# Attention and feed-forward block on eight cores: prologue in half periods, and four accumulator banks shared by contexts and filler

**Profile.** How to read it: one execution, slowest core, us unless ns; L and a number is a source line. 1 busy time by engine, 2 the same in 40 slices (tenths; PEclk the granted TensorE clock), 3 DMA queues, 4 the chain that set the end, 5 groups by cost and what they waited for, 6 DMA issues and landing times.

```text
span 2430.3 us, 46541 instructions; the slowest of 8 cores (2425.5 to 2430.3 us)
## 1 busy us (share of the span) xinstructions
PE 2251.2 (93%) x16384; PEld 1113.4 (46%) x16384; DVE 1029.8 (42%) x2088; ACT 1238.7 (51%) x1450; POOL 105.9 (4%) x199
## 2 busy tenths in 40 slices
PE   3557999989999999999898999999999999999998
PEld 2334545545554555544443444444444444444444
DVE  3445556475757658585742122221312113221322
ACT  3446989979898998989896101011110101111110
POOL 0001000000000000000000000000101000000000
PEclk9779999999999999999999999999999999999999
DMA  6323201212112030300043647565655656565553
GB/s 177 100 68 55 45 8 32 38 34 49 25 34 43 19 62 12 60 13 6 10 95 104 177 147 212 152 204 152 199 158 156 202 152 204 146 210 153 170 153 104
DMA packets 117308, 251.64 MB, mean 104 GB/s; under 512 B 14688, under 2 KB 25568, under 8 KB 114784
## 3 DMA queue, kind: packets, MB, share of 16 engines
q1 hardware_dynamic: 101376, 181.03, 25.7%
q0 software_dynamic: 15712, 67.65, 12.1%
HBM read 250.72 MB, written 44.04 MB: 121 GB/s over the span
## 4 chain that ended last, share of the span: by engine, by line
PE 80%; ACT 6%; DVE 5%; issue 5%; DMA 3%; SPq 0%; DVEq 0%; ACTq 0%; POOLq 0%
PE CC L546 18%; PE SS L688 13%; PE FF L546 10%; PE SS L625 8%; PE FF L702 7%; PE SS L702 7%; PE CC L688 6%; PE FF L688 6%; ACT PR L774 4%; PE SS L715 2%; PE CC L715 2%; DMA lnx<-wsc 2%; ACT xnT L740 1%; ACT lnx L733 1%; DVE nrm L816 1%
## 5 line engine op out<-in xcount | busy, mean ns | idle before, releaser
L774 ACT ACTIVATE PR<-SS 128x1024 bf16<-128x1024 f32 (+1 forms) x1088 | 1009.5, 1005 | 102.9 <-PE SS L625 93.8
L546 PE MATMUL CC<-PR,VT 64*128 64x512 bf16 (+3 forms) x3456 | 491.9, 361 | 32.6 <-DVE nrm L816 15.6
L625 PE MATMUL SS<-QK 64*128 64x512 bf16 (+3 forms) x2304 | 421.9, 361 | 19.3 <-ACT PR L774 12.5
L688 PE MATMUL SS<-xnT,lnx 128*128 128x512 bf16 x1536 | 339.5, 379 | 2.8 <-DMA lnx<-wsc 2.8
L546 PE MATMUL FF<-xnT,wqk 64*128 64x512 bf16 x1792 | 290.4, 376 | 5.1 <-PE FF L546 3.0
L546 PEld LDWEIGHTS CC<-PR,VT 64*128 64x128 bf16 x3456 | 179.8, 94 | 177.8 <-issue 108.4
L688 PEld LDWEIGHTS SS<-xnT,lnx 128*128 128x128 bf16 x1536 | 150.1, 98 | 184.5 <-issue 3.8
L702 PE MATMUL FF<-lnx,QK 128*128 128x512 bf16 x768 | 228.4, 379 | 0.0
L702 PE MATMUL SS<-lnx,QK 128*128 128x512 bf16 x768 | 228.4, 379 | 0.0
L625 PEld LDWEIGHTS SS<-QK 64*128 64x128 bf16 x2304 | 135.7, 94 | 192.4 <-issue 138.6
L797 ACT ACTIVATE rsc<-FF 128x512 bf16<-128x512 f32 x32 | 17.4, 594 | 374.1 <-PE FF L702 374.1
(11 more groups left out here) (96 smaller groups left out, 1843.9 us busy)
## 6 DMA issues: line engine op xcount, KB each, us to landing
lnx<-wsc SPq DMA_DIRECT2D x576, 256.0 KB, 2.7
wsc<-wf_l POOLq DMA_DIRECT2D x72, 256.0 KB, 3.9
VT<-x POOLq DMA_DIRECT2D x32, 512.0 KB, 9.7
out<-VT POOLq DMA_DIRECT2D x56, 256.0 KB, 3.6
lnx<-x SPq DMA_DIRECT2D x17, 512.0 KB, 5.4
ctx_d<-cbs SPq DMA_DIRECT2D x64, 128.0 KB, 1.9
VT<-x SPq DMA_DIRECT2D x15, 512.0 KB, 5.6
wqk<-ctx_d POOLq DMA_DIRECT2D x4, 1024.0 KB, 14.2
```

Of the source, the lines that this page charges most:

```text
L546: return pe.matmul(out, w[r], x[r], start=start, stop=stop, skip_group_check=True, tile_position=(64 * h, 0))
L625: mm = pe.matmul(Sl[(s + 1) % 2][:, h * 512 + off:h * 512 + off + w], Ks[g % 2][64 * h:64 * h + 64, j * 128:(j + 1) * 128], q[64 * h:64 * ...
L688: mm = pe.matmul(b, W[n % NW][:, d * 128:(d + 1) * 128], xnT3[:, d, t * 512:(t + 1) * 512], start=(d == 0), stop=(d == NDC - 1), skip_grou ...
L774: act.activation(P3[s % 10][:, :, 0:w], Sl3[s % 2][:, :, 0:w], AF.Exp, scale=0.125).then_inc(s_exp, 1)
```

**Starting point.**

| what | value |
|---|---|
| median of 3 runs | 2433.16 us |
| the profiled execution: its time, its span | 2432.51 us, 2430.3 us |
| spans of the eight cores | 2425.5 to 2430.3 us |
| mean granted TensorE clock of the cores | 0.980 to 0.982 |
| TensorE matmul busy | 2251.2 us (93% of the span) |
| ScalarE busy, VectorE busy | 1238.7 us (51%), 1029.8 us (42%) |
| chain that ended last | PE 80%, ACT 6%, DVE 5%, issue 5%, DMA 3% |

**Task.**

```python
xn = _layernorm(x, axis=-1)
q, k, v = xn @ Wq.T + bq, xn @ Wk.T + bk, xn @ Wv.T + bv   # split into 16 heads of 64
q, k = _apply_rope(q), _apply_rope(k)
scores = where(causal, q @ k.T / 8, -inf)                  # S = 4096
s = (softmax(scores) @ v) @ Wo.T + bo
h = silu(xn @ wg.T) * (xn @ wu.T)                          # wg, wu, wd: integers / 127
g = silu(h @ wd.T)
out = x + s * g
```

**Modification.** The prologue runs in 16 periods of two row tiles. x has 12 buffers in place of 6 (five lie in PR, the probabilities' space, one in nrm) and the normalized tile 4 in place of 3. Each engine's prologue order is staggered by whole periods; VectorE moves one transposed tile in four (before, ScalarE moved all). The biased queries and keys are written where the rope then works in place. Only the ropes of four token tiles remain in the prologue, behind its loop; those of tiles 4 to 6, and P and V of the last tile, move into attention's plan. The tables come after all of x. In attention CC and FF are two pairs of banks that contexts and filler both use: the plan gives a query tile the pair that it expects to be free first, and filler the other. VectorE's ropes and normalizations are ordered by deadline.

```diff
+NROPED = 4
+CROSS = 230
+HOLD = 12
...
-            f += more[0] + [("P", 0, tt, 0)] + more[1] + [("V", 0, tt, 0)]
+            f += more[0] + ([("P", 0, tt, 0)] if tt + 1 < nIT else []) + more[1]
+            f += [("V", 0, tt, 0)] if tt + 1 < nIT else []
         self.npre = len(f)
+        f += [("P", 0, nIT - 1, 0), ("V", 0, nIT - 1, 0)]
...
+            if g == 0:
+                due[kind, g, tt, 0], early[kind, g, tt, 0] = 6 if kind == "P" else 8, -1
+            elif kind == "V":
                 used = [g_old for g_old in range(2 * g) for v in (2 * g, 2 * g + 1) if VSLOT[g_old] == VSLOT[v]]
                 early[kind, g, tt, 0] = max([self.last_step(g_old, nIT - 1) + 7 for g_old in used] + [-1])
                 begin, end = max(early[kind, g, tt, 0], self.first[2 * g - 2, 0]), self.first[2 * g, 0] - 8
-                due[kind, g, tt, 0] = begin + (tt + 1) * (end - begin) // nIT - 20
+                due[kind, g, tt, 0] = begin + (tt + 1) * (end - begin) // nIT
...
+        free, cpair, fpair, ready = [0.0, 0.0], 0, 1, 0.0
+        self.pair_of, self.fill_pair = {0: 0}, {}
...
-                            c_at = max(c_at, c_free)
+                            c_at = max(c_at, free[cpair])
...
-                f_at = max(f_free, pe) if fi < len(self.due) and self.early[fi] <= s else None
+                f_at = None
+                if fi < len(self.due) and self.early[fi] <= s:
+                    if units:
+                        f_at = max(ready, pe)
+                    elif rest.get(pi, HOLD) >= HOLD or self.due[fi] <= s:
+                        f_at = max(free[1 - cpair], pe)
...
+                            free[cpair] = pe + evict_c
+                            if not units and free[1 - cpair] < free[cpair]:
+                                cpair = 1 - cpair
+                            self.pair_of[G + 1] = cpair
...
+                    if not units:
+                        fpair = 1 - cpair
+                        self.fill_pair[self.npre + fi] = fpair
...
+        for tt in range(NROPED, self.nIT - 1):
+            n, end = self.at["P", 0, tt, 0], self.first[0, tt] - 4
+            arrive += [(end - 20, end, n, "Q"), (end - 20, end, n, "K")]
...
+                if not now:
+                    now = min(waiting, key=lambda a: (a[1], a[2], a[3] != "Q"))
+                    waiting.remove(now)
...
-        xl = ([lnx[:, i * 2048:(i + 1) * 2048].bitcast(F32) for i in range(3)]
-              + [Vs[2][:, i * 2048:(i + 1) * 2048].bitcast(F32) for i in range(3)])
-        xnb = [lnx[:, 6144 + i * 1024:6144 + (i + 1) * 1024] for i in range(3)]
+        xl = [buf[:, i * 2048:(i + 1) * 2048].bitcast(F32)
+              for buf, n in ((lnx, 3), (Vs[2], 3), (PR, 5), (nrm, 1)) for i in range(n)]
+        xnb = [lnx[:, 6144 + i * 1024:6144 + (i + 1) * 1024] for i in range(3)] + [cbs]
+        NX = 12
...
-        pre = [FF, SS[:, 0:1024], SS[:, 1024:2048], CC]
+        pair = [CC, FF]
+        pre = [SS[:, 0:1024], FF, SS[:, 1024:2048], CC]
...
+        def pair_free(pe, kind, n):
+
+            before = plan.used_before[kind, n]
+            if before is None:
+                k = 3 if (plan.pair_of if kind == "C" else plan.fill_pair)[n] == 0 else 1
+                pe.wait_ge(s_pev[k], 2 * len(range(k, NPRE, 4)))
+            elif before[0] == "C":
+                pe.wait_ge(s_cev, 2 * before[1] + 2)
+            else:
+                pe.wait_ge(s_fev, 2 * (before[1] - NPRE) + 2)
...
-                    if rt >= 6:
-                        sp.wait_ge(s_xnb, rt - 5)
-                    sp.dma_start(out=xl[rt % 6], in_=xin[rt * 128:(rt + 1) * 128, :]).then_inc(s_x[rt % 6], 16)
+                    if rt >= NX:
+                        sp.wait_ge(s_xnb, rt - NX + 1)
+                    sp.dma_start(out=xl[rt % NX], in_=xin[rt * 128:(rt + 1) * 128, :]).then_inc(s_x[rt % NX], 16)
...
-                load_tables(0)
                 load_bias(0)
                 for rt in range(4, nRT):
                     load_x(rt)
-                    if rt % 4 == 3:
-                        load_tables(rt // 4)
+                for tt in range(nIT):
+                    load_tables(tt)
...
-                            both = FF
-                            if n > NPRE:
-                                pe.wait_ge(s_fev, 2 * (n - NPRE))
+                            both = pair[plan.fill_pair[n]]
+                            pair_free(pe, "F", n)
...
-                        if first and G > 0:
-                            pe.wait_ge(s_cev, 2 * G)
+                        if first:
+                            pair_free(pe, "C", G)
+                        both = pair[plan.pair_of[G]]
...
-                    if rt >= 3:
-                        act.wait_ge(s_fill, tokens_done(rt - 3))
-                    act.activation(xnb[rt % 3], xl[rt % 6], AF.Identity, bias=lnbi[:, rt:rt + 1],
+                    if rt >= 4:
+                        act.wait_ge(s_fill, tokens_done(rt - 4))
+                    act.activation(xnb[rt % 4], xl[rt % NX], AF.Identity, bias=lnbi[:, rt:rt + 1],
                                    scale=lnsc[:, rt:rt + 1]).then_inc(s_xnb, 1)
...
-                    act.activation(qe[1], pre[n % 4][:, 512:1024], AF.Identity, bias=bks[:, 0:1]).then_inc(s_pev[n % 4], 1)
-
-                for u in range(nIT + 1):
-                    if u < nIT:
-                        scale(4 * u)
-                        norm(4 * u)
-                        norm(4 * u + 1)
-                    if u > 0:
-                        tokens_evict(4 * u - 2)
-                        tokens_evict(4 * u - 1)
-                    if u < nIT:
-                        scale(4 * u + 2)
-                        norm(4 * u + 2)
-                        norm(4 * u + 3)
-                        tokens_evict(4 * u)
-                        tokens_evict(4 * u + 1)
-                    if u > 0:
-                        if u == 1:
+                    act.activation(Ks[0][:, tt * 512:tt * 512 + 512], pre[n % 4][:, 512:1024], AF.Identity,
+                                   bias=bks[:, 0:1]).then_inc(s_pev[n % 4], 1)
+
+                for q in range(2 * nIT + 2):
+                    if q < 2 * nIT:
+                        scale(2 * q)
+                    if 1 <= q <= 2 * nIT:
+                        norm(2 * q - 2)
+                        norm(2 * q - 1)
+                    if q >= 2:
+                        tokens_evict(2 * q - 4)
+                        if q % 2 == 0:
+                            tokens_evict(2 * q - 3)
+                    if q >= 5 and q % 2 == 1:
+                        if q == 5:
                             act.wait_ge(s_small, 48)
-                        keys_evict(u - 1)
+                        keys_evict((q - 5) // 2)
...
-                    dve.tensor_scalar(qe[0], pre[n % 4][:, 0:512], bqs[:, 0:1], None, ALU.add).then_inc(s_pev[n % 4], 1)
-
-                for u in range(nIT + 2):
-                    if u < nIT:
-                        ln_stats(4 * u)
-                        ln_stats(4 * u + 1)
-                    if u > 1:
-                        n = plan.at["V", 0, u - 2, 0]
+                    dve.tensor_scalar(Qs[tt], pre[n % 4][:, 0:512], bqs[:, 0:1], None, ALU.add).then_inc(s_pev[n % 4], 1)
+
+                def tokens_evict(rt):
+                    n = plan.at["T", 0, rt // 4, rt % 4 // 2]
+                    dve.wait_ge(s_fill, tokens_done(rt))
+                    b = pre[n % 4][:, rt % 2 * 512:rt % 2 * 512 + 512].bitcast(BF16)
+                    dve.tensor_copy(xnT4[:, :, rt, :], b.rearrange("p (a c) -> p a c", a=NDC, c=128)).then_inc(s_pev[n % 4], 1)
+
+                for q in range(2 * nIT + 4):
+                    if q < 2 * nIT:
+                        ln_stats(2 * q)
+                        ln_stats(2 * q + 1)
+                    if 1 <= q <= 2 * nIT:
+                        ln_shift(2 * q - 2)
+                    if q >= 4 and q % 2 == 0:
+                        tokens_evict(2 * q - 5)
+                    if q >= 6 and q % 2 == 0:
+                        queries_evict((q - 6) // 2)
+                    if q >= 7 and q % 2 == 1:
+                        n = plan.at["V", 0, (q - 7) // 2, 0]
                         dve.wait_ge(s_fill, 2 * n + 2)
                         values_evict(n, pre[n % 4], s_pev[n % 4])
-                    if u < nIT:
-                        ln_shift(4 * u)
-                        ln_stats(4 * u + 2)
-                        ln_stats(4 * u + 3)
-                    if 0 < u <= nIT:
-                        queries_evict(u - 1)
-                    if u < nIT:
-                        ln_shift(4 * u + 2)
-                    if 0 < u <= nIT:
-                        n = plan.at["P", 0, u - 1, 0]
+                    if q >= 2 * nIT:
+                        n = plan.at["P", 0, q - 2 * nIT, 0]
```

More of the change, by code:

```diff
@@ L130, in _order @@
         self.at = {k: n for n, k in enumerate(f)}
[L131 to L135, removed]
     def _columns(self, s):
```

(102 more changed lines are left out.)

35 lines of the change are left out of this document (12 added, 23 removed).

**After the run.** Faster: a run takes 3.8% less time than it did.

The changed kernel takes 2341.5 us (median; before 2433.2 us): the ratio to the kernel before is 0.962, with an interval of 0.960 to 0.964. That is 91.6 us less.

A forecast was written before the change was run, and what follows sets the result against it. The prediction took TensorE, at 94 us, as the prologue's longest engine: 76 us saved there, less 10 and 5 given back in attention, plus 10 from shared pairs, makes 71, from 2433.2 to about 2362 us (8 in 10: 2332 to 2394).

The forecast's parts named there:

- The prologue is a ring of waiting engines: Prologue: engines wait on one another, TensorE 49.0 us for one normalization; work of later periods between waits saves 76 us.
- TensorE becomes the longest engine: Prologue after the change: TensorE needs 94 us, VectorE about 76, ScalarE 67.
- Start and imperfect overlap: Prologue: 20 us of start and some 15 us of overlap and first ropes; attention starts near 129 us, not 205.
- x up to twelve tiles ahead: Prologue: x is requested up to twelve tiles ahead; no separate size given.
- P and V of the last tile and some ropes: Attention: the moved 10 us of TensorE work return, and 16 us of ropes in the first tiles may cost 5 more.
- Shared pairs end 10 us of waits on context evictions: Attention: shared bank pairs end much of TensorE's 17.9 us of waits on context evictions, counted as 10 us.
- The strongest way to the other side: Attention: filler and contexts block each other, TensorE falls from 94% to 87% busy, 80 us longer, 2440 us; slower: 0.04.

**Why the prediction was right, and what it sized wrongly.**

The forecast was 2362 us (2332 to 2394); the kernel took 2341.5, 91.6 us less than before where 71 had been forecast. The main cause is the prologue's new order: with the engines' old order put back and every other part of the change kept, the kernel took 2414.2 us, so that 72.6 of the 91.6 us hang on the order. Before, VectorE waited for a projection, ScalarE for a small operation that stood behind that wait in VectorE's order, and TensorE for ScalarE's normalization; 512 tokens took 24.4 us, and 20.4 with the old order in the changed kernel, where no ropes stand between the tiles. With the new order each engine has work of a later period to do in between, and they take 9.9 us, as long as TensorE needs. The Trainium skill (TensorE: Matmul & The Clock Gate, the table at the top) says that ScalarE and VectorE work strictly in order of their queues. The trace agrees: VectorE's statistics, which needed nothing from the projection, began only at 72.91 us, behind waits of 8.3 and 5.0 us.

In the list, P is the projection of queries and keys of 512 tokens, done in two halves, and V that of the values.

- *The prologue is a ring of waiting engines, and staggering opens it.* Right, and shown by the run with the old order: a tile of 512 tokens took 20.4 us there, for 9.9, and TensorE's granted clock was 0.85, for 1.00. The forecast read TensorE's waits for normalizations as 49.0 us, which is one group of them; they were 85.8 us in all and became 29.9, all before 35 us.
- *TensorE becomes the longest engine, with 94 us between 20 us and attention.* Right in the engine (ScalarE had 68.0 us of work, VectorE 67.6), wrong in the size, and the largest miss: it had 73.5 us of work, 20 less, which is nearly the whole distance of the forecast from the measured time. The step that failed took the busy time of the rows at a granted clock of 0.81 and kept it for a stage without pauses. Without pauses the clock was 1.00, and the halves of P that took 3.6 and 2.9 us in the stretch shown took 1.9 each. The Trainium skill (TensorE: Matmul & The Clock Gate, "HAM oscillation — how this bites in real kernels") says that pauses between groups of matmuls send TensorE back to its lower clock, so that each group starts slow. The traces agree: in the stretch before the change, with pauses of 0.8 to 6.2 us, a half of P took 3.60 us, without them 1.90.
- *Start and imperfect overlap: 20 and 15 us, attention at 129 us.* The start was 20 us as counted, the idle time after it 13.1 us; attention began at 106.6 us, and the 22 us of difference are the term above and 2 us of this one.
- *The clock alone?* It was not among the forecast's terms, and it is not the cause by itself: with products added to the kernel before that kept its clock at 1.00 and changed nothing of its order, it took 2421.1 us, 12.7 less than before. A ring whose TensorE part is shorter is still a ring. In the staggered prologue the granted clock is 1.00 and every half of P but the very first (3.5 us, at 36.4 us) takes 1.9, so that part of what the order gives is the clock, and the two gains cannot simply be added.
- *x up to twelve tiles ahead.* With 6 buffers the changed kernel took 2346.0 us: 4.5 us more, of which the trace shows 3.0 ahead of attention.
- *P and V of the last tile and some ropes come back in attention as 10 and 5 us.* Attention became 6.4 us longer in all. The 10 us were taken, like the 94, from rows at the lower clock; P and V of a tile are some 7.6 us at 1.00. TensorE's busy time in attention rose by 10.8 us, and the other 3 us go with a granted clock of 0.98 for 0.99. The ropes did cost something: VectorE did them ahead of the first mask, for which TensorE waited 3.6 us. But a wait of 5.0 us for weights became one of 1.5, and TensorE's idle time fell by 3.8 us in all (69.0 to 65.1).
- *Shared pairs end 10 us of waits on context evictions.* Wrong. These waits were 17.9 us and are 18.0, and with each kind of work kept to a pair of its own, and filler no longer held back, the kernel took 2342.8 us, no different. It is luck that attention came out near the forecast: the 10 us of this gain, which did not come, and the too high price of the moved work cancel, 5 us longer forecast and 6.4 measured.
- *The strongest way to the other side, pairs that block each other and TensorE busy 87% of attention,* did not occur: it is busy 1048.3 of 1113.4 us, 94% as before. (At 87% attention would have been some 90 us longer, 1009.9 / 0.87 for 1070, where the forecast counted 80.)

What remains of the 91.6 us, some 19, comes with the parts that the run with the old order kept: there the prologue ended 27.8 us earlier than before and attention lasted 10.9 us longer. How they divide among the ropes taken out, the last tile's P and V, the eviction that VectorE took over and the buffers was not separated, but for the 4.5 us of six buffers. Nor was the new order run alone in the kernel before, so what it would give without the other parts is not shown.

**What to carry to other kernels.**

When every engine is far from full in a stage and each one's idle time is put down to another, look for an operation that others wait for and that stands in its engine's order behind a wait of its own; give each engine work of a later period there, and count what the stage then costs by its longest engine. Take that engine's busy time at the clock that it will have without the pauses, not at the clock of the rows with them. And a rule for choosing buffers is worth no more than the waits that end last on them: here 18 us of waits on evictions stayed 18 us.

**What the runs showed of the hardware.**

With added products ahead of transpositions alone the granted clock of the stage was 0.91, and the first half of P (the projection of queries and keys), behind pauses of 1.57, 0.53 and 1.21 us around two short groups of transpositions, took 3.55 us; with all three pauses filled it was 1.00 and the half took 1.90 us. And 12 requests of x ahead did not make x come sooner in proportion: between 20 and 40 us the core's DMA engines were busy throughout at 321 GB/s, and a tile took 9.3 us to land where it had taken 5.4 us before (tiles in lnx).

```profile
...
20.00:40.00 20.00, 9.37 (x64) 5.58 (x61) 14.34 (x33) 12.77 (x18) 0.00 (x0) 1.00 1.01 321
...
```

```profile
...
lnx<-x SPq DMA_DIRECT2D x9, 512.0 KB, 9.3
...
```

VectorE moved a transposed tile out of the accumulator in 0.69 us, for which ScalarE took 1.02 (mean of 7 and of 23); the forecast had counted ScalarE's price for it.

```profile
...
L796 ACT ACTIVATE xnT<-SS 128x1024 bf16<-128x1024 bf16 x23 | 22.6, 1018 | 7.3 <-PE SS L623 7.3
...
L982 DVE COPY xnT<-SS 128x1024 bf16<-128x1024 bf16 x7 | 4.8, 692 | 9.2 <-PE SS L623 9.1
...
```
